# Reading the row of numbers of the one-hot comparison from PSUM in a graph-network kernel's attention

## What was changed

`hots` takes the row of numbers as an argument, and `hot`, its only caller, gives it columns 128 to 255 of psC in place of `iota_row`. At the start of each of the three attention stages one new VectorE instruction copies `iota_row` there; VectorE waits for it before it goes on. Nothing else moves. The new line stands at L1769, so every later line of the changed kernel has a number higher by one.

```diff
-            def hots(slot, k, groups):
+            def hots(numbers, slot, k, groups):
 
                 n = U * groups
                 return v.tensor_tensor(HOT[:, slot:slot + groups, :, :].rearrange("p s k n -> p (s k) n"),
-                                       iota_row[:, :].unsqueeze(1).broadcast_to([P, n, P]),
+                                       numbers.unsqueeze(1).broadcast_to([P, n, P]),
                                        REL[:, ds(k, n)].unsqueeze(2).broadcast_to([P, n, P]), ALU.is_equal)
...
                 link(v.memset(lone[:, :], -BIG))
+                link(v.tensor_copy(psC[:, P:2 * P], iota_row[:, :]))
                 t = Stage(f"attend{l}")
...
                 def hot(it, n):
 
-                    hots(n % 8, 8 * U * it + U * n, 2).then_inc(SEM["hot_built"], 2)
+                    hots(psC[:, P:2 * P], n % 8, 8 * U * it + U * n, 2).then_inc(SEM["hot_built"], 2)
```

## The program it belongs to

```python
def _gat_layer(x, src, dst, W, a_src, a_dst, b):
    N = x.shape[0]
    H, C = a_src.shape
    h = (x @ W).reshape(N, H, C)
    alpha_s = jnp.einsum('nhc,hc->nh', h, a_src)
    alpha_d = jnp.einsum('nhc,hc->nh', h, a_dst)
    e = jax.nn.leaky_relu(alpha_s[src] + alpha_d[dst], NEG_SLOPE)
    m = jax.ops.segment_max(e, dst, num_segments=N)
    m = jnp.where(jnp.isfinite(m), m, 0.0)
    ex = jnp.exp(e - m[dst])
    den = jax.ops.segment_sum(ex, dst, num_segments=N)
    alpha = ex / (den[dst] + 1e-16)
    msg = h[src] * alpha[:, :, None]
    out = jax.ops.segment_sum(msg, dst, num_segments=N)
    return out.reshape(N, H * C) + b
...
for l in range(W.shape[0]):
    x = jax.nn.relu(_gat_layer(x, src, dst, W[l], att_src[l], att_dst[l], bias[l]))
```

## Baseline

| what | value |
|---|---|
| runs | 12902.06, 12917.15, 12916.29 us; median 12916.29 |
| profiled execution, its own time | 12913.76 us |
| its span | 12911.9 us |
| granted TensorE clock, mean | 0.626 |
| busy: PE | 6375.1 us (49%) |
| busy: PEld | 5484.1 us (42%) |
| busy: DVE | 5751.3 us (45%) |
| busy: ACT | 1887.1 us (15%) |
| busy: POOL | 8319.3 us (64%) |
| first and last start of an attention gather | 6039.9 and 12838.8 us |

### Its profile

The page is one execution under the profiler, slowest core; times in us unless marked ns, Lnnn a source line. Parts: engine busy times, 40 slices in busy tenths (PEclk is TensorE's granted clock), DMA queues, the critical chain, the costliest instruction groups (busy, mean ns, idle before and its releaser), DMA issues.

```text
span 12911.9 us, 134309 instructions
## 1 busy us (share of the span) xinstructions
PE 6375.1 (49%) x36085; PEld 5484.1 (42%) x36085; DVE 5751.3 (45%) x16150; ACT 1887.1 (15%) x4810; POOL 8319.3 (64%) x8396
## 2 busy tenths in 40 slices
PE   0198821455555559995444444444444443444443
PEld 0188611234444447774333333333333343333333
DVE  8455300133222341224555555555555564555555
ACT  0199300044444430000000000000000000000000
POOL 1877777467777730002777777577777757777775
PEclk8555765766666659997555555555555555555555
DMA  8144511122222207663222222222222222222222
GB/s 271 23 103 103 145 48 40 53 56 54 53 53 53 53 17 238 213 211 115 64 64 64 65 64 64 53 64 64 64 65 64 64 55 62 64 64 66 64 64 56
DMA packets 1052968, 1038.36 MB, mean 80 GB/s; under 512 B 641834, under 2 KB 758358, under 8 KB 1052336
## 3 DMA queue, kind: packets, MB, share of 16 engines
q1 hardware_dynamic: 704544, 611.05, 16.3%
q0 software_dynamic: 264160, 337.47, 12.9%
q10 hardware_dynamic: 83664, 82.78, 2.0%
HBM read 935.74 MB, written 96.55 MB: 80 GB/s over the span
## 4 chain that ended last, share of the span: by engine, by line
POOL 59%; issue 21%; PE 11%; DVE 5%; ACTq 2%; DMA 1%; DVEq 1%; ACT 0%; POOLq 0%; SPq 0%; PEldq 0%
POOL sb_HG L565 46%; POOL edge_counts L626 13%; PE sums L958 3%; ACTq L651 2%; DVE sb_ACC L1938 1%; PE psA L958 1%; PE psB L958 1%; PE sums L895 1%; PE psC L958 1%; PE psD L958 1%; DMA sb_HG<-attention_table,sb_NOW 1%; PE psA L843 1%; PE psD L853 0%; PE psD L877 0%; PE psC L853 0%
## 5 line engine op out<-in xcount | busy, mean ns | idle before, releaser
L565 POOL DMA_INDIRECT sb_HG<-attention_table,sb_NOW x4992 | 5070.1, 1016 | 1571.8 <-issue 1490.5
L895 PE MATMUL sums<-sb_HG 128*128 128x100 f32 x9984 | 2078.1, 400 | 447.5 <-issue 439.6
L895 PEld LDWEIGHTS sums<-sb_HG 128*128 128x128 f32 x9984 | 2045.3, 314 | 457.5 <-issue 457.5
L626 POOL DMA_INDIRECT edge_counts<-sb_HG x1625 | 1631.1, 1004 | 765.3 <-issue 495.0
L565 POOL DMA_INDIRECT sb_HG<-feature_table,sb_NOW x1612 | 1522.2, 944 | 556.3 <-issue 490.8
L1938 DVE TENSOR_TENSOR sb_ACC<-sb_ACC,sums 128x100 f32 x4992 | 1273.7, 255 | 933.3 <-PE sums L895 357.9
L905 PEld LDWEIGHTS sums<-sb_HG 128*128 128x128 f32 x6656 | 1325.6, 300 | 314.9 <-issue 314.7
L905 PE MATMUL sums<-sb_HG 128*128 x6656 | 1341.6, 385 | 143.3 <-ACT sb_HG L695 72.1
L1477 DVE TENSOR_TENSOR sb_ACC<-sb_ACC,sums 128x97 f32 (+1 forms) x3328 | 848.7, 255 | 605.9 <-PE sums L905 136.6
L1071 PE MATMUL psD<-sb_ident,sb_SB 128*128 128x128 f32 x156 | 74.1, 475 | 2099.1 <-DVE sb_SB L1819 2099.1
L760 ACT ACTIVATE psC<-sb_SB 128x128 f32<-128x128 f32 x156 | 43.8, 281 | 6590.8 <-DVE sb_SB L1891 6590.8
(11 more groups left out here) (443 smaller groups left out, 9052.2 us busy)
## 6 DMA issues: line engine op xcount, KB each, us to landing
sb_HG<-edge_counts SPq DMA_DIRECT2D x1152, 256.0 KB, 3.3
sb_H<-rel_rows SPq DMA_DIRECT2D x312, 512.0 KB, 3.8
sb_HG<-attention_table,sb_NOW POOLq DMA_INDIRECT x4992
sb_HG<-in_edge_attr_dram SPq DMA_DIRECT2D x201, 384.0 KB, 3.5
edge_counts<-sb_LW ACTq DMA_DIRECT2D x12, 6272.0 KB, 42.5
edge_counts<-sb_HG POOLq DMA_INDIRECT x1625
sb_HG<-feature_table,sb_NOW POOLq DMA_INDIRECT x1612, 2.5
sb_EA<-in_edge_attr_dram SPq DMA_DIRECT2D x201, 128.0 KB
```

What stands on the lines that cost most here:

```text
L565: pool.indirect_dma_start(to, None, rows, bass.IndirectOffsetOnAxis(ap=index, axis=0)).then_inc(landed, 16)
L626: pool.indirect_dma_start(every_count, bass.IndirectOffsetOnAxis(ap=slot_of[:, f:f + 1], axis=0), tally[:, f:f + 1], None).then_inc(scatte ...
L895: last = nc.tensor.matmul(bank[:, k // 4, k % 4 * width:(k % 4 + 1) * width], HOT[:, hot, k, :], G[:, slot, k, 0:width], start=True, stop= ...
```

## A guess before measuring

GpSimd's gathers were taken to pace the attention batches, with VectorE and PE waiting. Profiled 12913.8 - 329 of stalls = 12584.8, other terms costing nothing; 2.5 us up to the median gave 12587 us, range 12562 to 12630.

## On the chip

New time over old: 0.9751, so faster.

| | before | changed |
|---|---|---|
| median of the runs, first comparison | 12909.17 us (4) | 12587.68 us (4; 12576.05 to 12593.88) |
| profiled execution, own time and span | 12913.76, 12911.9 us | 12586.61, 12584.8 us |
| GpSimd busy | 8319.3 us | 7995.8 us |
| VectorE busy | 5751.3 us | 5776.1 us |

The ratio is 0.9751, with a 95% interval of 0.9734 to 0.9768: 2.5% faster. Two later comparisons of the same kernel gave 0.9743 [0.973, 0.9757] and 0.9746 [0.9732, 0.9759].

A forecast was written before the change was run, and what follows sets the result against it.

The forecast's parts named there:

- The mechanism: L1467 with both inputs in SBUF holds attention gathers at L565 until it ends; with one input in PSUM it wouldn't.
- The stalls removed: Attention gathers at L565: of 356 us excess over undisturbed gathers, 329 us go, all of it on the path.
- small delays: Attention gathers delayed by instructions other than the comparison, such as L1805: 5.5 ns each, 27 us over 4992.
- I take them to go on at that rate: Attention gathers: delays from other instructions stay at 27 us after the change, so 356 - 27 = 329 us go.
- the upper end of the range: Freed gathers meet instructions behind a comparison at two to three times the rate: 54 to 81 us remain, up to 12640.
- The comparison's own time: L1467 on VectorE: no change from 2.28 to 2.29 us; at L1915's rate 0.08 us more a batch, hidden.
- The copy: VectorE, once per attention stage, 128 columns to psC: 0.3 us, cost 0 behind a 32.57 us wait for gathers.
- What is late next: Attention batches: GpSimd still paces, 40.2 us in place of 42.5; VectorE's wait falls from 11.6 to about 9.3 us.
- and so would be 9 us more per batch: Attention batches: VectorE's idle 11.6 us would hide even 9 us more comparison time per batch.
- Rival 1: Nothing changes: L1467 holds gathers by its output, or its second SBUF input contends regardless of the first; 12916 us, chance 0.05.
- Rival 2: Attention gathers: only part goes, through partial holding or over 80 us of small delays; half gives 12751 us, chance 0.05.
- Rival 3: L1467 at a quarter rate from PSUM takes 9.1 us; VectorE then sets 44.6 us per batch: 13244 us, chance 0.02.

## Afterwards

### Why the prediction was right

It said 12587 us, and 12587.7 was measured. That agreement is closer than the working deserves; point by point:

- **The mechanism**, two SBUF inputs of one VectorE instruction against a gather that reads its indices from SBUF. Shown for the comparison's side: with either input in PSUM no gather is held by it (changed kernel, targets in PSUM), with one comparison of two the cost is half, with twice the comparisons it is twice. What within the gather waits, the reading of the index column or something else that it does in SBUF, wasn't tried.
- **The stalls removed.** The term was 329 us; it measured 356 - 39 = 317. The total of 356 was right, its split wasn't: the comparisons' part was 340.6 us where the sum has 329, and the small delays were 15.5 where it has 27. Those that stay, taken as 27 again, came to 35 to 39. The step that missed is "I take them to go on at that rate"; they grew two and a half times, as its "two to three times" allowed, but from a lower base. Gathers that once waited for the comparison now meet the instructions behind it. At 7002.80 in the changed kernel one takes 1.13 us beside an L1806 (L1805 of before) that starts at 7002.64, right behind a comparison:

```profile
7002.80 1.13 POOL L565 DMA_INDIRECT sb_HG<-attention_table,sb_NOW  x1 [0.30 <-issue]
```

```profile
7000.44 2.28 DVE L1467 TENSOR_TENSOR sb_HG<-psC,sb_REL 128x2048 f32<-128x2048 f32 x1
7002.64 0.48 DVE L1806 TENSOR_SCALAR sb_EA<-sb_H,sb_iota_col 128x1024 bf16<-128x1024 bf16 x1
```

  That is what the upper end of the range stood for. The 7 us by which the stages ahead of attention were shorter made good most of it in the profiled execution. In the medians the gain is 12909.2 - 12587.7 = 321.5 us; the forecast took 329 off a median of three runs, 12916.3, that was 7.1 us above that of the comparison. Both times the closeness of the number is luck.
- **The comparison's own time.** No change expected; 2286 ns on average before, 2283 after.
- **The copy.** 0.3 us expected, 0.29 measured; a cost can't be seen (ratio 1.0 with the copy alone).
- **What is late next.** 9.3 us of waiting forecast for VectorE; 1542.7 us of waiting for gathers over 156 batches, 32.4 of it in the longest, give 9.9 on average, and the batches shown 9.37 and 9.46. The batch of 40.2 us came as forecast. What held only with a limit is "and so would be 9 us more per batch": the last batch of each stage has no such cover, as the doubled comparison showed.
- **Rival 1**, with the inference of the Trainium skill's page "SBUF — State Buffer", section "Who interferes with whom", that a tensor_tensor takes only the read interface and so doesn't stall descriptor generation: no run agrees as far as indirect DMAs go. The comparison, a tensor_tensor, held them for 1.1 us each. The rule that precedes it there, at most one SBUF input and no contention, agrees with the comparison in every run. L1805 has one tensor input and holds gathers all the same; whether its column counts as a second input or its mode does it, no run separates.
- **Rival 2.** Its threshold of 80 us of small delays wasn't reached: 39.
- **Rival 3.** The comparison is as fast from PSUM as from SBUF, 2283 and 2286 ns. But its price list was sound: 9.33 us for four comparisons in a row gave 44.7 us per batch and 1.0326 of the time before.

One line ahead of the prediction is off: `hot_next(2)` stands behind a batch's third request to PE, not the fourth. Nothing rests on it.

### What to carry to other kernels

Where GpSimd's indirect DMAs set the pace, compare the mean of one with its median; a few durations of twice the length, each ending a fixed time after a VectorE instruction, name the one that holds them. If that instruction has two inputs in SBUF, try moving the smaller one to idle PSUM: here it freed the gathers at no cost in VectorE time, and the longest such instruction made 341 of the 356 us. A slower VectorE instruction can be the better one where VectorE waits anyway; at the ends of the stages, where it doesn't, its extra time is paid in full.

### What the runs showed of the hardware beyond the expected

- A gather that waits goes on between two VectorE instructions that would both hold one, with 0.1 us between them: 1.11 us of delay per instruction, not the whole pair's 4.7. That gather's last 0.82 us run under the second instruction undisturbed. And a gather that starts together with such an instruction isn't held; the instruction takes 0.04 us longer.
- A tensor_scalar with its tensors in SBUF (bf16, 1024 columns, 0.48 us) delays gathers as well, though it has one tensor input; with a column in PSUM as the second input of a tensor_tensor it takes 1.21 us and no gather is seen held by it.
- An undisturbed gather's mean differs between executions of the same stage: 943.5 to 945.9 ns. Over the 8229 indirect DMAs of the kernel that would be 20 us, an estimate; the medians of the kernel before differ by up to 41 us between the comparisons.
